# Cross attention, self attention and experts in one kernel: gate work and weight loads moved into the self attention

**Trace summary.** The page is one execution under the profiler, slowest core; times in us unless marked ns, Lnnn a source line. Parts: engine busy times, 40 slices in busy tenths (PEclk is TensorE's granted clock), DMA queues, the critical chain, the costliest instruction groups (busy, mean ns, idle before and its releaser), DMA issues. The chain is left out here.

```text
span 780.3 us, 19505 instructions
## 1 busy us (share of the span) xinstructions
PE 597.3 (77%) x5814; PEld 480.2 (62%) x5815; DVE 481.1 (62%) x1423; ACT 363.2 (47%) x836; POOL 310.0 (40%) x338
## 2 busy tenths in 40 slices
PE   2779999999978978978978994601888798799600
PEld 0747877876857757757657884601767676677500
DVE  6568888887737667767577532485344444355468
ACT  2046666664616536636446341301555455455424
POOL 7141111112112133243233032038777677655564
PEclk9999999999958989989889555555899999999955
DMA  7686555531303023113024003402222222211055
GB/s 144 116 155 117 102 100 100 98 60 22 62 1 63 29 33 63 34 29 61 20 40 64 6 1 109 144 21 58 77 78 73 67 80 79 70 51 48 18 175 148
DMA packets 59722, 54.97 MB, mean 70 GB/s; under 512 B 12712, under 2 KB 47085, under 8 KB 59655
## 3 DMA queue, kind: packets, MB, share of 16 engines
q1 hardware_dynamic: 50792, 42.98, 28.2%
q0 software_dynamic: 4640, 9.07, 3.3%
q10 hardware_dynamic: 4224, 2.10, 0.9%
HBM read 23.82 MB, written 11.67 MB: 45 GB/s over the span
## 5 line engine op out<-in xcount | busy, mean ns | idle before, releaser
L352 PEld LDWEIGHTS bank<-v,pt_sb 128*64 128x64 f32 x2048 | 142.3, 150 | 37.6 <-issue 31.5
L352 PE MATMUL bank<-v,pt_sb 128*64 128x18 f32 x2048 | 155.0, 221 | 0.0
L418 ACT ACTIVATE probs<-shifted 128x512 f32<-128x512 f32 x128 | 80.2, 627 | 78.3 <-DVE shifted L463 77.7
L423 ACT ACTIVATE pt_sb<-bank 128x512 f32<-128x512 f32 x128 | 75.2, 587 | 75.2 <-PE bank L337 75.1
L457 DVE TENSOR_REDUCE row_max<-bank 128x8 f32<-128x512 f32 x128 | 87.1, 681 | 29.0 <-PE bank L326 28.9
L463 DVE TENSOR_TENSOR shifted<-bank,row_max 128x512 f32<-128x512 f32 x128 | 88.5, 691 | 5.1
L1465 PE MATMUL bank<-xe_hi,w_hi 128*128 128x128 f16 x288 | 67.0, 233 | 31.6 <-DVE xe_lo L1503 23.5
L337 PE MATMUL bank<-ident,probs 128*128 128x128 f32 x512 | 89.4, 302 | 1.8 <-ACT probs L418 1.5
L1728 POOL DMA_INDIRECT y_rows<-y_out,dest x72 | 71.4, 992 | 45.5 <-DVE y_out L1645 31.1
L1707 POOL DMA_INDIRECT sent_rows<-rows_out,slots_out x64 | 66.4, 1038 | 55.3 <-DVE slots_out L1563 36.4
L1475 PE MATMUL bank<-w,hidden 128*128 x576 | 85.9, 294 | 0.9 <-ACT hidden L1395 0.8
(11 more groups left out here) (219 smaller groups left out, 1073.8 us busy)
## 6 DMA issues: line engine op xcount, KB each, us to landing
q_stack<-qj_hi SPq DMA_DIRECT2D x64, 128.0 KB, 4.4
xr<-sent_rows SPq DMA_DIRECT2D x72, 65.0 KB
ctx_dup<-in_ctx SPq DMA_DIRECT2D x16, 256.0 KB, 4.3
q_stack<-qj_lo SPq DMA_DIRECT2D x32, 128.0 KB, 4.4
y_in<-y_rows SPq DMA_DIRECT2D x8, 512.0 KB, 3.7
xa<-in_x SPq DMA_DIRECT2D x8, 256.0 KB, 3.6
ctxT<-in_ctxT SPq DMA_DIRECT2D x8, 256.0 KB, 4.7
k_stack_x<-k_hi SPq DMA_DIRECT2D x16, 128.0 KB, 4.1
```

The source lines that it names most:

```text
L352: ins = nc.tensor.matmul(o[:, T, j, :, :], pt_sb[b % 2][:, T * P + j * S:T * P + (j + 1) * S], v[par][:, b * STACKS + T, j, :, :], start=T ...
L418: nc.scalar.activation(probs[b % 2][:, :, :], shifted[b % 2][:, :, :], ACT.Exp).then_inc(p.exp, 1)
L423: nc.scalar.activation(pt_sb[b % 2][:, :], pt_bank[b % 2][:, :], ACT.Copy).then_inc(p.pt_sb, 1)
```

**Old kernel.**

| | us |
|---|---|
| median of 3 runs | 784.46 |
| lowest and highest | 783.19, 790.06 |
| profiled execution, own time | 782.85 |
| its span, first to last instruction | 780.3 |
| mean granted TensorE clock of full | 0.851 |

**Task.**

```
x = x + cross_attention(layernorm(x), ctx, mask)       # 16 heads, causal and key mask
z = layernorm(x)
x1 = layernorm(z + self_attention(z) @ Wo + bo) * g1 + be1   # rotary q and k, 16 heads of 8
logits = x1 @ Wg + bg                                  # 8 experts
p, i = top_k(softmax(logits), 2); p = p / sum(p)
y_e = gelu(x1 @ W1[e] + b1[e]) @ W2[e] + b2[e]         # 128 -> 512 -> 128
x = x + layernorm(x1 + sum over the two chosen e of p_e * y_e) * g2 + be2
```

**Change tried.** Gate work. In group g of the self attention (g from 2) TensorE turns x1 of group g-2 straight from `zs` at the end of batch 4 (into `bank_a`) and multiplies it with Wg at the end of batch 5 (into `bank_b`); ScalarE copies x1T in batch 4, VectorE adds the bias in batch 5 and takes the group's top two in batch 7. Groups 6 and 7 follow after the last batch. outT now waits for the x1T copy of this group, the projection for its logits, since they share the banks. `renormed` moves from batch 4 to batch 1. The routing block begins with the subtraction of the two top values.

Weights. Each self attention group loads W1 and W2 of one expert on SyncE's queue, around the stacks; ScalarE makes its `w1_hi` in batch 6, VectorE its `w1_lo` in batch 7, and W1's one buffer is used again for the next expert. The gate's small loads go to the front of the queue. To make room, buffers of the cross attention lie in the memory of the expert weights. TensorE and VectorE have the eight groups of the self attention written out, where four of them were a loop.

The diff, cut to its core:

```diff
@@ -47,7 +47,8 @@
 N_TILES = N_TOK // P
 TOP = 2
 REGION = N_TOK + P
-RENORM_AT = 4
+RENORM_AT = 1
+GATED = GROUPS - 2
 EARLY = 3
...
+        k_stack = {"x": [w1_lo[:, i * STACKS * TOK:(i + 1) * STACKS * TOK].rearrange("p (t n) -> p t n", n=TOK) for i in range(2)],
                    "f": [sba(f"k_stack_f{i}", [P, STACKS, TOK], F16) for i in range(2)]}
         v = [sba(f"v{i}", [P, NB * STACKS, 2, 2, VW]) for i in range(2)]
...
@@ -357,6 +375,8 @@
             pe.wait_ge(p.heads, TILES * (g + 1))
             p.pe_bank_a_free(pe, g)
+            if p.name == "f":
+                hold(pe, pm.xT, min(g, GATED) if isinstance(g, int) else g)
             for i in range(TILES):
                 ins = nc.tensor.transpose(bank_a[:, i * P:(i + 1) * P], heads_out[par][:, i, :], ident[:, :])
             ins.then_inc(p.outT_ps, 1)
@@ -365,6 +385,8 @@
             pe.wait_ge(p.outT, g + 1)
             p.pe_bank_b_free(pe, g)
+            if p.name == "f":
+                hold(pe, pm.logits, min(g, GATED) if isinstance(g, int) else g)
             for i in range(TILES):
                 ins = nc.tensor.matmul(bank_b[:, i * D:(i + 1) * D], heads_outT[:, i * P:(i + 1) * P], p.w_out[:, :],
                                        start=True, stop=True)
@@ -401,9 +423,14 @@
                             pe_outT(pe, p, g - 1, 1 - par)
                         if b == 6:
                             pe_project(pe, p, g - 1)
+                    p.pe_gate(pe, g, b)
                     prepare_ahead(p.pe_prepare, p.pe_prepare_after, pe, g, par, b)
-            loop_groups(pe, body)
+            if p.name == "f":
+                for g in range(GROUPS):
+                    body(g, g % 2)
+            else:
+                loop_groups(pe, body)
             g, n = GROUPS - 1, B
             pe_values(pe, p, n - 3, NB - 3, 1, g)
             pe_transpose(pe, p, n - 1, NB - 1)
@@ -445,12 +472,13 @@
                         act_outT(act, p, g - 1)
                     if b == RENORM_AT and not (isinstance(g, int) and g < 2):
                         p.act_renorm(act, g - 2)
...
             act_pt(act, p, B - 1, NB - 1)
             p.act_renorm(act, GROUPS - 2)
             act_outT(act, p, GROUPS - 1)
-            p.act_renorm(act, GROUPS - 1)
+            p.act_last(act)
         def dve_max(dve, p, n, b):
             dve.wait_ge(p.scores, n + 1)
@@ -556,8 +584,13 @@
                     prepare_ahead(p.dve_prepare, p.dve_prepare_after, dve, g, par, b)
                     if not first(g) and b == 6:
                         p.dve_residual(dve, g - 1)
-            loop_groups(dve, body)
+                    p.dve_gate(dve, g, b)
+            if p.name == "f":
+                for g in range(GROUPS):
+                    body(g, g % 2)
+            else:
+                loop_groups(dve, body)
             g = GROUPS - 1
             for i in (TILES - 2, TILES - 1):
                 dve_heads(dve, p, g * TILES + i, i, g, 1)
...
@@ -787,6 +822,92 @@
                                            bias=center2[:, i:i + 1], scale=rstd2[:, i:i + 1])
             ins.then_inc(pf.renormed, 1)
+        def gate_turn(pe, G):
+            pe.wait_ge(pf.scaled, G + 2)
+            for i in range(TILES):
+                ins = nc.tensor.transpose(bank_a[:, i * P:(i + 1) * P], group_tiles(zs, G)[:, i, :], ident[:, :])
+            ins.then_inc(pm.xT_ps, 1)
+        def gate_product(pe, G):
+            pe.wait_ge(pm.xT, G + 1)
+            for i in range(TILES):
+                ins = nc.tensor.matmul(bank_b[:, i * E:(i + 1) * E], x1T[:, i * P:(i + 1) * P], wg[:, :], start=True, stop=True)
+            ins.then_inc(pm.gate_ps, 1)
+        def gate_copy(act, G):
+            act.wait_ge(pm.xT_ps, G + 1)
+            hold(act, pm.gate_ps, G)
+            nc.scalar.activation(x1T[:, :], bank_a[:, :], ACT.Copy).then_inc(pm.xT, 1)
+        def gate_logits(dve, G):
+            dve.wait_ge(pm.gate_ps, G + 1)
+            nc.vector.tensor_tensor(group_tiles(logits, G), bank_b[:, 0:TILES * E].rearrange("p (i e) -> p i e", e=E),
+                                    bg[:, :].unsqueeze(1).broadcast_to([P, TILES, E]), ALU.add).then_inc(pm.logits, 1)
+        def gate_top(dve, G):
+            dve.wait_ge(pm.logits, G + 1)
+            for i in range(TILES):
+                ins = nc.vector.max(group_tiles(top, G)[:, i, :], group_tiles(logits, G)[:, i, :])
+            ins.then_inc(pm.topped, 1)
+            dve.wait_ge(pm.topped, G + 1)
+            pass_alone(dve, pm)
+            for i in range(TILES):
+                ins = nc.vector.max_index(group_tiles(top_i, G)[:, i, :], group_tiles(top, G)[:, i, :], group_tiles(logits, G)[:, i, :])
+        def split_hi(act, e):
+            act.wait_ge(f_weights, 16 * (len(f_loads) + e + 1))
+            at = slice(e * FF, (e + 1) * FF) if isinstance(e, int) else bass.ds(e * FF, FF)
+            nc.scalar.activation(w1_hi[:, at], w1[:, :], ACT.Copy, scale=W1_SCALE).then_inc(pm.w1_hi, 1)
+        def split_lo(dve, e):
+            dve.wait_ge(pm.w1_hi, e + 1)
+            at = slice(e * FF, (e + 1) * FF)
+            nc.vector.scalar_tensor_tensor(w1_lo[:, at], w1[:, :], W1_SCALE, w1_hi[:, at], ALU.mult, ALU.subtract).then_inc(pm.w1_lo, 1)
+        def gated(g):
+            return not (isinstance(g, int) and g < GROUPS - GATED)
+        def f_pe_gate(pe, g, b):
+            if gated(g) and b == 4:
+                if isinstance(g, int) and g == GROUPS - GATED:
+                    pe.wait_ge(pm.gate_weights, 16 * len(gate_loads))
+                f_banks_free(pe, g - 1)
+                gate_turn(pe, g - 2)
+            if gated(g) and b == 5:
+                gate_product(pe, g - 2)
+        def f_act_gate(act, g, b):
+            if gated(g) and b == 4:
+                gate_copy(act, g - 2)
+            if b == 6:
+                split_hi(act, g)
+        def f_dve_gate(dve, g, b):
+            if gated(g) and b == 5:
+                if isinstance(g, int) and g == GROUPS - GATED:
+                    dve.wait_ge(pm.gate_weights, 16 * len(gate_loads))
+                gate_logits(dve, g - 2)
+            if gated(g) and b == 7:
+                gate_top(dve, g - 2)
+            if b == 7:
+                split_lo(dve, g)
+        def f_act_last(act):
+            for G in range(GATED, GROUPS):
+                if G == GROUPS - 1:
+                    f_act_renorm(act, G)
+                gate_copy(act, G)
+        pf.act_last = f_act_last
+        pf.pe_gate, pf.act_gate, pf.dve_gate = f_pe_gate, f_act_gate, f_dve_gate
         pf.pe_prepare, pf.act_prepare, pf.dve_prepare = f_pe_prepare, f_act_prepare, f_dve_prepare
         pf.dve_residual, pf.act_renorm = f_dve_residual, f_act_renorm
...
-            mask_rows = sbx("mask_rows", [S + 1, B, S], BF16)
+            mask_rows = w1_hi[0:S + 1, :].bitcast(BF16).rearrange("p (b t) -> p b t", t=S)
...
@@ -1167,16 +1288,21 @@
             return
+        assert E == GROUPS
         with nc.Block() as block:
             @block.sync
             def _(sp):
-                def body(g, par):
-                    if exists(g + 1):
-                        sp_stacks(sp, pf, g + 1, 1 - par)
-                loop_groups(sp, body)
                 for dst, src in gate_loads:
                     sp.dma_start(dst, src).then_inc(pm.gate_weights, 16)
+                for g in range(GROUPS):
+                    hold(sp, pm.w1_lo, g)
+                    sp.dma_start(w1[:, :], a["W1"][g]).then_inc(f_weights, 16)
+                    if exists(g + 1):
+                        sp_stacks(sp, pf, g + 1, 1 - g % 2)
+                    sp.dma_start(w2[:, g * FC * D:(g + 1) * FC * D].rearrange("p (c d) -> p c d", d=D),
+                                 a["W2"][g].rearrange("(c p) d -> p c d", p=P)).then_inc(pm.weights, 16)
+                for dst, src in weight_loads:
+                    sp.dma_start(dst, src).then_inc(pm.weights, 16)
             @block.gpsimd
             def _(pool):
@@ -1200,6 +1326,9 @@
             @block.vector
             def _(dve):
                 dve_phase(dve, pf)
+                for G in range(GATED, GROUPS):
+                    gate_logits(dve, G)
+                    gate_top(dve, G)
             @block.scalar
             def _(act):
@@ -1209,6 +1338,12 @@
             @block.tensor
             def _(pe):
                 pe_phase(pe, pf)
+                for G in range(GATED, GROUPS):
+                    pe.wait_ge(pf.residual, GROUPS + 1)
+                    hold(pe, pm.xT, G)
+                    gate_turn(pe, G)
+                    hold(pe, pm.logits, G)
+                    gate_product(pe, G)
         if phases == 2:
...
                 @block.sync
                 def _(sp):
-                    for dst, src in weight_loads:
-                        sp.dma_start(dst, src).then_inc(pm.weights, 16)
                     sp.wait_ge(pm.table, 1)
...
@@ -1366,17 +1481,9 @@
                 @block.scalar
                 def _(act):
```

(69 more changed lines are left out.)

35 lines of the change are left out of this document (9 added, 26 removed).

**Outcome.** The kernel now needs 5.3% less time.

The changed kernel takes 748.01 us (median of 4 runs, 740.08 to 752.32); the kernel before took 787.26 beside it (4 runs, 783.19 to 791.29). The ratio is 0.947 with a 95% interval of 0.935 to 0.958. In a second set of rounds it was 743.63 us and 0.948 (0.935 to 0.960). Medians are of all runs; the ratios leave out single disturbed ones. The forecast of 758.0 with 737 to 770 holds both, but the kernel is some 10 us faster than the likeliest case.

What follows compares the result with a forecast made beforehand. No engine is full; the limits are a dependent chain before the experts, a GpSimd send beside VectorE's splits, and pauses in self attention. 782.85 - 21.9 - 3.5 + 0.5 gives 758.0 us, range 737 to 770.

Steps and rivals of the forecast that it cites:

- The tail: Routing between attention and experts: only group 7's gate work stays on the path to top_f; 21.9 us gained.
- The splits: Start of the expert stage: without the w_lo splits GpSimd's 4.64 us send takes 0.96; 3.5 us gained.
- The attention: Self attention: early renormed and added gate work mostly fill pauses; +0.5 us in sum.
- -2.8 + 0.4 + 2.9 = +0.5: Self attention: sum in us of groups 2 to 5 together, group 6, and group 7 at half clock.
- the term of -0.7: Self attention, groups 2 to 5: added TensorE work fills the pause for normed, 0.7 us won in each.
- rival 1: Self attention: the clock no longer falls, group 7 and groups 2 to 5 get shorter; -18 us, 740; chance 0.21.
- Rival 2: Self attention: gain lost, as the clock falls already in batch 5 (778) or loads delay the q stack (773); chance 0.10.
- a sign of being wrong: Self attention: the clock falling before batch 6 would show the forecast wrong.
- Rival 3: Self attention: the turn waits for zs, 6.1 us in six groups; +37 us, 795; chance 0.05.

Runs made afterwards that it cites:

- the fills: The changed kernel with discarded TensorE products in the pause before group 7's scores, 742.96 us; with more of them in the drain too, 736.12 us.

**Why the prediction was right, and where not.**

**The tail.** Right: -22.5 against -21.9, and piece by piece. (The terms add up to 484.8 and not 484.9, which changes nothing.)

**The splits.** Right in size (-3.6 against -3.5) and in cause, with the condition that the runs added: no gap between them. That it takes two SBUF inputs was assumed and is not shown.

**The attention.** This is the step that failed: "-2.8 + 0.4 + 2.9 = +0.5". Measured -9.4. Its mechanics hold: zs ahead of the turn by 1.6, the gate work 0.60 + 0.40 + 0.96, the wait for `normed` under 0.5 us, group 7 at the lower level for most of its length. Group 7 grew by 1.0 us instead of 2.9 (38.3 to 39.3): the clock was up for its first 1.2 us and again for 3.4 us from 447.3, where before it stayed down. Group 6 came as forecast, +0.4. The large part is the term of -0.7 in each of groups 2 to 5: it took only the shorter wait for `normed`, at a clock taken as before. The periods from one k product to the next went from 30.3, 29.7, 30.3 and 32.1 us to 29.8, 28.0, 27.5 and 26.9, 10.1 in sum instead of 2.8. By an estimate from the figures above, 15.7 us less at half speed are worth up to 7.9 us, and 6.8 us less of idle time roughly pay for the added turns and products (4 x 1.56 us); the clock is then most of the gain in this profile. In three others with this attention TensorE is at the lower level for 22.4 us and idle for 8.6 in these periods, at 113.2 or 113.3 us in all: there fewer low stretches and less idle time share the gain about evenly. Both are what the term left out. That is the partial form of rival 1, whose 4.4 for these groups was too small as well, and whose group 7 did not come. Five further profiles with the changed kernel's attention give 232.8, 235.6, 235.6, 237.0 and 241.8 us, so the profiled 233.6 is on the short side: against the one profile before, 243.1, the term is -1 to -10, with -7.5 in the middle. The scatter lies in groups 6 and 7; the periods of groups 2 to 5 alone are 110.4 to 113.3 us in these six profiles, against 122.4. How the 10 us divide between the parts of the change is open. With the early renormed alone they are 116.2 in its one profile, and the time shows no gain; with the early renormed, splits and loads but no gate work they are 121.4. So it takes the gate work; the one run that has it without the early renormed also has the long waits for zs.

**Rival 1** would have been priced well where it holds: for group 7 it worked out 13.6 us, and the fills gave 10.9 with the drain still at the lower level and 12.7 with the drain filled too (39.3 to 26.6 us). It did not come there by itself, as 2.43 us of pause remained before group 7, where 1.3 had been estimated, and 1.47 was still enough in another profile. **Rival 2**: the clock does fall in batch 6 (385.9), which the forecast named as a sign of being wrong if it came earlier; it costs 3.4 us at the low level and not two batches plus the rest of the group. **Rival 3** is real, 1.6 us away, and its price, 67 us in one profile, is nearly double the +37.

**Not forecast and not explained.** The expert stage behind its start, 184.5 us before and 179.0 after. Twelve profiles of the changed kernel and its variants show 179.0 to 182.7, the two of the kernel before and its variant 184.5 and 185.2; GpSimd waits there 31.1 and 30.4 us for y_out, against 22.0 to 27.4 in the twelve. Putting the splits back gave 182.7 and 181.5. About 3 us hence seem to belong to another part of the change, which no run isolates. And the scatter between runs has a place: the self attention begins anywhere from 222.1 to 234.7 us, in kernels whose code ahead of it is the same, late where the clock is low around 52 to 76 us in the cross attention.

**What to carry to other kernels.**

Price a pause of TensorE by what the clock does behind it, not by its length: here 1.5 us cost 10.9, and 36 us of waits cost 67. Work moved into such a pause can have a negative cost, so look for where the pause goes next (from `normed` to the q stack here) and whether something fills it there too. When a long run of two-input VectorE instructions stands beside GpSimd's issues, spread it out, or leave small gaps.

**What was not expected of the hardware.**

- GpSimd's indirect DMA issue took 4.65 us beside eight two-input VectorE instructions back to back (4.89 us), 1.14 to 1.15 us when waits spread them out (a start each 0.72 us instead of each 0.60), and 0.96 us beside eight copies from PSUM, with or without waits. The Trainium skill (GPSIMD Engine Reference, section Specifications) tells of contention with instructions that have two SBUF inputs; the trace agrees, with 4.65 us, and all but 0.2 us of it was gone when the instructions were spread out.
- Two discarded products, 2.1 us in a pause, kept the clock at 0.92 over the next 25 us, against 0.52 without them.
